# Group statistics of later batches: TensorE's sum over the partitions replaced by a block transpose, a ScalarE sum and a trip through memory

### What is the reference?

```python
def _gn(v, G=16, eps=1e-5):
    B_, H_, W_, C_ = v.shape
    g = v.reshape(B_, H_, W_, G, C_ // G)
    m = jnp.mean(g, axis=(1, 2, 4), keepdims=True)
    s = jnp.var(g, axis=(1, 2, 4), keepdims=True)
    return ((g - m) / jnp.sqrt(s + eps)).reshape(v.shape)

xf = x.reshape(b, c, n)                      # x is _gn(x) here
q = jnp.einsum('oc,bcn->bon', Wq, xf) + bq[None, :, None]
k = jnp.einsum('oc,bcn->bon', Wk, xf) + bk[None, :, None]
v = jnp.einsum('oc,bcn->bon', Wv, xf) + bv[None, :, None]
content_content = jnp.einsum('bci,bcj->bij', q, k)
rel = (rel_h + rel_w).reshape(c, n)
content_position = jnp.einsum('cp,bcj->bpj', rel, q)
attention = jax.nn.softmax(content_content + content_position, axis=-1)
out = jnp.einsum('bcj,bij->bci', v, attention)
# result: x + out
```

### Which lines change?

From batch 2 on no matmul takes the sum over the partitions. VectorE writes the 16 group sums of a partition into a 32-wide row of `part` (the rest is zero), turns each 32x32 block, and ScalarE sums along the free axis with `accum_out`, scaled by 1/COUNT, which leaves one value per group and block of 32 partitions. ScalarE's queue stores these 128 values to memory in pieces of 4 bytes and, a step later, reads them back to all partitions. VectorE then sums the four blocks. Steps: the mean of b+2 is summed and turned at step 3 (step 6 before), read back from step 4 and used at step 6; the variance of b+1 is summed at step 0 as before, read back from step 1 and used at step 2. The statistics leave the SLOTS, so the stage banks are used by u and v alone. The load of x for batch b+2 is issued ahead of batch b's moves of blocks and no longer behind its second pair.

```diff
-MIDDLE = {0: [("u", 2)], 1: [("u", 3), ("var", 1)], 2: [("v", 0)], 3: [("v", 1)],
-          4: [("v", 2)], 5: [("u", 0)], 6: [("u", 1)], 7: [("mean", 2), ("v", 3)]}
+MIDDLE = {0: [("u", 2)], 1: [("u", 3)], 2: [("v", 0)], 3: [("v", 1)],
+          4: [("v", 2)], 5: [("u", 0)], 6: [("u", 1)], 7: [("v", 3)]}
...
-        part = sb("part", [P, 2, GROUPS])
+        part = sb("part", [P, 2, Q32])
+        part_t = sb("part_t", [P, 2, Q32])
+        folded = sb("folded", [P, 2])
+        spill = sb("spill", [P, 2, Q32])
+        everywhere = sb("everywhere", [P, 2, P])
+        by_quad = nc.dram_tensor("by_quad", (2, P), F32).ap()
...
             def batch(b, z, first=False, load=True):
+                if load:
+                    load_front(b + 2, z)
                 move_pair(b, 0)
...
                 move_pair(b, 1)
                 if not first:
                     load_resid(b, 0)
-                if load:
-                    load_front(b + 2, z)
                 move_pair(b, 2)
...
                 dst = bank_of(which, part_of)[:, 0:GROUPS]
-                if not at_once(nb):
-                    mm = pe.matmul(dst, share[:], part[:, int(var), :], start=True, stop=True)
-                elif var:
+                if var:
...
+            def fold(nb, v):
+
+                act.wait_ge(part_turned[v], nb - 1)
+                act.activation(spill[:, v], part_t[:, v], ACT.Copy, scale=1.0 / COUNT, bias=EPS / P if v else 0.0,
+                               accum_out=folded[:, v:v + 1]).then_inc(fold_done[v], 1)
+                act.wait_ge(fold_done[v], nb - 1)
+                act.dma_start(by_quad[v:v + 1, :].rearrange("a (p b) -> (a p) b", b=1), folded[:, v:v + 1]).then_inc(fold_out[v], 16)
+
+            def spread_out(nb, v):
+
+                act.wait_ge(fold_out[v], nb * 16 - 16)
+                act.dma_start(everywhere[:, v], by_quad[v].partition_broadcast(P)).then_inc(fold_in[v], 16)
...
                     if s in (3, 4) and not last:
                         z_high(b + 1, (z + 1) % 2, s - 3, False)
+                    if s == 0 and not last:
+                        fold(b + 1, 1)
+                    if s == 1 and not last:
+                        spread_out(b + 1, 1)
+                    if s == 3 and part_of == "middle":
+                        fold(b + 2, 0)
+                    if s == 4 and part_of == "middle":
+                        spread_out(b + 2, 0)
...
+            def turn_part(nb, v):
+                dve.wait_ge(sumsq_done if v else sum_done, nb + 1 if v else summed(nb))
+                dve.transpose(part_t[:, v], part[:, v]).then_inc(part_turned[v], 1)
+
+            def over_quads(nb, v, dst, done):
+                dve.wait_ge(fold_in[v], nb * 16 - 16)
+                dve.tensor_reduce(dst[:], everywhere[:, v].rearrange("p (i g) -> p g i", i=QUADS)[:, 0:GROUPS], AX.X, ALU.add).then_inc(done, 1)
...
                     if s == 0 and not last:
                         sum_squares(b + 1)
+                        turn_part(b + 1, 1)
                     if s in (1, 5):
                         finish(b - 1, s // 4)
                     if s == 2 and not last:
-                        read_var(b, 1, part_of)
+                        over_quads(b + 1, 1, var_eps, var_done)
                     if s == 4 and not last:
                         z_low(b + 1, (z + 1) % 2, 0)
+                    if s == 3 and further:
+                        sum_x(b + 2, z)
+                        turn_part(b + 2, 0)
                     if s == 6 and further:
-                        sum_x(b + 2, z)
-                    if s == 7 and further:
-                        read_mean(b, 2, part_of)
+                        over_quads(b + 2, 0, mean, mean_done)
                         centre(b, 2, z, 0, part_of)
...
+            dve.memset(part[:], 0.0)
             for k in range(KC):
                 local_stats(0, k)
```

More of the change, by code:

```diff
@@ L20 @@
 AHEAD = [("mean", 0), ("var", 0), ("u", 0), ("u", 1)]
-MIDDLE = {0: [("u", 2)], 1: [("u", 3), ("var", 1)], 2: [("v", 0)], 3: [("v", 1)],
-          4: [("v", 2)], 5: [("u", 0)], 6: [("u", 1)], 7: [("mean", 2), ("v", 3)]}
+MIDDLE = {0: [("u", 2)], 1: [("u", 3)], 2: [("v", 0)], 3: [("v", 1)],
+          4: [("v", 2)], 5: [("u", 0)], 6: [("u", 1)], 7: [("v", 3)]}
 SLOTS = {"first": {0: [("mean", 1), ("u", 2), ("var", 1)], 1: [("u", 3)], 2: [("v", 0)], 3: [("v", 1)], 4: [("v", 2)],
-                   5: [("u", 0)], 6: [("u", 1)], 7: [("v", 3), ("mean", 2)]},
+                   5: [("u", 0)], 6: [("u", 1)], 7: [("v", 3)]},
          "middle": MIDDLE,
-         "late": {**MIDDLE, 7: [("v", 3)]},
+         "late": MIDDLE,
          "last": {0: [("u", 2)], 1: [("u", 3)], 2: [("v", 0)], 3: [("v", 1)], 4: [("v", 2)], 5: [], 6: [], 7: [("v", 3)]}}
@@ L166, in attention_block @@
         rstd_done = sem("rstd_done")
+        part_turned = [sem(f"part_turned{v}") for v in range(2)]
+        fold_done = [sem(f"fold_done{v}") for v in range(2)]
+        fold_out = [sem(f"fold_out{v}") for v in range(2)]
+        fold_in = [sem(f"fold_in{v}") for v in range(2)]
+        mean_done = sem("mean_done")
+        var_done = sem("var_done")
         z_scaled = [sem(f"z_scaled{k}") for k in range(KC)]
@@ L601, in first_batch @@
                         turned_high(0, s)
+                    if s == 5:
+                        fold(2, 0)
+                    if s == 6:
+                        spread_out(2, 0)
                 for k in range(KC):
@@ L665, in sum_x @@
                 dve.wait_ge(x_in, nb * 16 - 16)
-                dve.tensor_reduce(part[:, 0, :], grouped_sum_view(whole(front[:, z])), AX.XY, ALU.add).then_inc(sum_done, 1)
+                dve.tensor_reduce(part[:, 0, 0:GROUPS], grouped_sum_view(whole(front[:, z])), AX.XY, ALU.add).then_inc(sum_done, 1)
             def sum_squares(nb):
                 dve.wait_ge(squared, nb * KC - KC)
-                dve.tensor_reduce(part[:, 1, :], grouped_sum_view(whole(squares[:])), AX.XY, ALU.add).then_inc(sumsq_done, 1)
+                dve.tensor_reduce(part[:, 1, 0:GROUPS], grouped_sum_view(whole(squares[:])), AX.XY, ALU.add).then_inc(sumsq_done, 1)
+            def turn_part(nb, v):
[4 more added lines that the diff above has]
+                dve.tensor_reduce(dst[:], everywhere[:, v].rearrange("p (i g) -> p g i", i=QUADS)[:, 0:GROUPS], AX.X, ALU.add).then_inc(done, 1)
             def local_stats(nb, k):
@@ L699, in centre @@
             def centre(b, ahead, z, k, part_of):
-                dve.wait_ge(stage_read, stage_use(b, ("mean", ahead), part_of) + 1)
+                if at_once(b + ahead):
+                    dve.wait_ge(stage_read, stage_use(b, ("mean", ahead), part_of) + 1)
+                else:
+                    dve.wait_ge(mean_done, b + ahead - 1)
                 f = by_group(front[:, z, k, :])
@@ L833, in first_batch @@
                         z_low(1, 1, 0)
-                    if s == 7:
+                    if s == 5:
                         sum_x(2, 0)
+                        turn_part(2, 0)
                     if s in (3, 6, 7):
@@ L839, in first_batch @@
                 turned_low(0, 7)
-                read_mean(0, 2, "first")
+                over_quads(2, 0, mean, mean_done)
                 centre(0, 2, 0, 0, "first")
@@ L923, in centre @@
             def centre(b, ahead, z, part_of, k=1):
-                pool.wait_ge(stage_read, stage_use(b, ("mean", ahead), part_of) + 1)
+                if at_once(b + ahead):
+                    pool.wait_ge(stage_read, stage_use(b, ("mean", ahead), part_of) + 1)
+                else:
+                    pool.wait_ge(mean_done, b + ahead - 1)
                 f = by_group(front[:, z, k, :])
@@ L928, in scale_z @@
             def scale_z(b, ahead, z, part_of, blocks=range(KC)):
-                pool.wait_ge(stage_read, stage_use(b, ("var", ahead), part_of) + 1)
+                if at_once(b + ahead):
+                    pool.wait_ge(stage_read, stage_use(b, ("var", ahead), part_of) + 1)
+                else:
+                    pool.wait_ge(var_done, b + ahead - 1)
                 pool.tensor_tensor(rstd[:], var_eps[:], power[:], ALU.pow).then_inc(rstd_done, 1)
```

### What does the profiler show before the change?

The page is one execution under the profiler, slowest core; times in us unless marked ns, Lnnn a source line. Parts: engine busy times, 40 slices in busy tenths (PEclk is TensorE's granted clock), DMA queues, the critical chain, the costliest instruction groups (busy, mean ns, idle before and its releaser), DMA issues.

```text
span 1802.0 us, 25384 instructions
## 1 busy us (share of the span) xinstructions
PE 1784.6 (99%) x8668; PEld 1509.0 (84%) x8668; DVE 1484.7 (82%) x1651; ACT 1115.9 (62%) x1409; POOL 564.9 (31%) x292
## 2 busy tenths in 40 slices
PE   7999999999999999999999999999999999999999
PEld 6788888888888888888888888888888888888888
DVE  6888888888888888888888888888888888888866
ACT  3666666666666656666666666666666666666654
POOL 3233333232332333323333323233233333232310
PEclk8999999999999999999999999999999999999999
DMA  2565445555455554455454545544555445455445
GB/s 68 139 155 137 128 110 154 132 128 140 116 140 129 144 146 120 113 147 144 128 131 117 148 128 136 144 116 128 136 149 134 128 111 154 131 129 142 117 115 129
DMA packets 121078, 236.07 MB, mean 131 GB/s; under 512 B 14048, under 2 KB 14816, under 8 KB 121056
## 3 DMA queue, kind: packets, MB, share of 16 engines
q1 hardware_dynamic: 119968, 235.19, 51.2%
q10 hardware_dynamic: 1088, 0.59, 0.1%
HBM read 67.96 MB, written 33.55 MB: 56 GB/s over the span
## 4 chain that ended last, share of the span: by engine, by line
PE 97%; DVE 1%; issue 1%; POOL 0%; ACT 0%; DMA 0%; ACTq 0%; DVEq 0%; POOLq 0%
PE scores L407 38%; PE sums L429 13%; PE sums L431 12%; PE sums L430 12%; PE stage L388 3%; PE stage L390 3%; PE stage L389 3%; PE stage L373 3%; PE stage L375 3%; PE stage L374 3%; PE stage L352 0%; PE scores L465 0%; PE scores L467 0%; PE scores L466 0%; POOL rstd L930 0%
## 5 line engine op out<-in xcount | busy, mean ns | idle before, releaser
L774 DVE TENSOR_REDUCE neg_max<-scores 128x1 f32<-128x1024 f32 x256 | 312.9, 1222 | 152.1 <-PE scores L407 149.4
L759 DVE TENSOR_TENSOR pt_lo<-pt_raw,pt_hi 128x1024 fp32r<-128x1024 f32 x252 | 381.7, 1514 | 43.1 <-ACT pt_hi L558 40.0
L946 POOL TENSOR_TENSOR u_lo<-u_sum,u_hi 128x512 fp32r<-128x512 f32 x126 | 163.2, 1295 | 769.7 <-ACT u_hi L538 769.7
L429 PE MATMUL sums<-pt_hi,v_hi 128*128 128x512 f32 x1008 | 392.5, 389 | 1.0 <-DVE resid L785 0.8
L431 PE MATMUL sums<-pt_hi,v_lo 128*128 128x512 f32 x1008 | 392.2, 389 | 0.0
L430 PE MATMUL sums<-pt_lo,v_hi 128*128 128x512 f32 x1008 | 392.1, 389 | 0.0
L769 DVE STREAM_TRANSPOSE blocks<-probs 128x1024 f32<-128x1024 f32 x256 | 317.6, 1241 | 87.6 <-ACT probs L571 83.9
L571 ACT ACTIVATE probs<-probs,row_inv 128x1024 f32<-128x1024 f32 x256 | 295.5, 1154 | 128.5 <-DVE row_inv L779 128.5
L565 ACT ACTIVATE probs<-scores,neg_max 128x1024 f32<-128x1024 f32 x256 | 284.6, 1112 | 142.7 <-DVE neg_max L774 141.1
L407 PE MATMUL scores<-z_hi,u_hi 128*128 128x512 f32 x1024 | 321.1, 395 | 2.9 <-DVE z_lo L718 2.9
L407 PE MATMUL scores<-z_lo,u_hi 128*128 128x512 f32 x1024 | 317.4, 391 | 0.0
(11 more groups left out here) (77 smaller groups left out, 2272.2 us busy)
## 6 DMA issues: line engine op xcount, KB each, us to landing
pt_raw<-blocks SPq DMA_DIRECT2D x512, 256.0 KB, 4.7
resid<-in_x SPq DMA_DIRECT2D x64, 512.0 KB, 5.4
out<-resid SPq DMA_DIRECT2D x63, 512.0 KB, 5.3
front<-in_x SPq DMA_DIRECT2D x30, 1024.0 KB, 8.0
front<-in_x SPq DMA_DIRECT2D x4, 512.0 KB, 4.8
out<-resid SPq DMA_DIRECT2D x4, 128.0 KB, 2.0
wq_sb<-in_L_conv_Wq ACTq DMA_DIRECT2D x1, 256.0 KB, 3.0
wk_sb<-in_L_conv_Wk ACTq DMA_DIRECT2D x1, 256.0 KB, 3.9
```

The source lines that it names most:

```text
L429: pe.matmul(sums[:, c, :], v_hi[:, t, w], pt_hi[:, slot, j, :], start=(t == 0), stop=False)
L759: dve.tensor_tensor(lo, of_tiles(pt_raw[:, h], 2 * quarter), hi.bitcast(F32), ALU.subtract).then_inc(pt_lo_done, 1)
L774: dve.tensor_reduce(neg_max[:, s % 2:s % 2 + 1], scores[s % 2][:], AX.X, ALU.max, negate=True).then_inc(max_done, 1)
L946: pool.tensor_tensor(u_lo[:, m, at], u_sum[:, c % 2, :], u_hi[:, m, at].bitcast(F32), ALU.subtract).then_inc(u_ready, 1)
```

### What were the times without the change?

| | |
|---|---|
| time, median of 3 runs | 1801.38 us (1801.31 to 1801.56) |
| profiled execution | 1803.78 us, span 1802.0 us |
| granted TensorE clock, mean | 0.997 of full speed |
| PE busy | 1784.6 us (99%) |
| DVE (VectorE) busy | 1484.7 us (82%) |
| ACT (ScalarE) busy | 1115.9 us (62%) |
| POOL (GpSimd) busy | 564.9 us (31%) |
| DMA | mean 131 GB/s; x loads of 1 MB, median 8.0 us from issue to landing |

### What was predicted before the run?

The prediction took TensorE, busy 99% of the span with 97% of the chain, as the bound: 1801.4 - 13.8 = 1787.6 us, plus 0.4 us for small waits, gave 1788 us, range 1784 to 1806.

### Faster or slower?

Change in run time: +2.4%.

The changed kernel took 1843.99 us (median of 4 runs, 1839.50 to 1851.52) against 1801.45 us for the kernel before: a ratio of 1.024, 95% interval 1.020 to 1.0281. It is slower by 42.5 us. The profiled execution took 1839.98 us, its span is 1838.2 us, and the clock was 0.996 of full speed, as before (0.997).

What follows compares the result with a forecast made beforehand.

Steps and rivals of the forecast that it cites:

- The removed matmuls are worth 60 x 0.23 = 13.8 us: TensorE's stream from batch 2 on: one statistics matmul fewer per mean and per variance, 0.23 us each, 13.8 us gained.
- The sum over x in step 3 delays step 4 by about 1.3 us and takes it from a slack of 1.9 us: VectorE, steps 3 and 4: 2.29 us sum, 1.22 us idle; 1.3 us delay against 1.9 us slack before TensorE wants z_lo.
- About 0.6 us of slack is left, so TensorE keeps running: GpSimd's z_lo, second group of u0: about 0.6 us should remain before TensorE wants it, so TensorE would not wait.
- The strongest way to the other side: ScalarE's issues or delayed 4-byte round trips cost 1 us beyond the slack in 30 batches: 1818 us; slower: 0.16.
- The early x load is far from its use: Load of x, moved earlier into step 0: claimed to be far from its use; no cost given.

### Why was the prediction wrong?

The prediction said 1788 us (1784 to 1806), faster; measured were 1843.99 us against 1801.45, slower by 2.4%.

The main cause of the slowdown: the 0.5 KB stores of the statistics take about 8 us each and meet other transfers at two places of every batch. The mean's store goes out 0.6 us ahead of the second pair of moves (four transfers of 256 KB that bring turned scores to the partitions where the value product needs them), and these land after 9.8 us instead of 7.7 (medians). The variance's store queues behind the 1 MB load of x, lands after 8.3 us, and with its 4.5 us read-back closes a loop of VectorE, ScalarE and DMA that took 56.05 us in the batch read, more than a batch of the kernel before (55.28). Shown by runs: without the transfers the changed kernel took 1790.41 us; with all of them, but the x load and the mean's store at other times, 1794.90 us.

Point by point:

- *The removed matmuls are worth 60 x 0.23 = 13.8 us.* Right. Without the transfers and the waits for them the kernel was faster than before by 0.68% (0.51 to 0.84), about 12 us, and a batch took 54.81 us instead of 55.28, which is 2 x 0.23 us. Reading a small matmul's cost from the distance of starts in a dense stream is sound.
- *The sum over x in step 3 delays step 4 by about 1.3 us and takes it from a slack of 1.9 us.* The new order costs nothing: with it alone the kernel took 1803.75 us, ratio 1.0006 (0.9996 to 1.0016). The wait watched here, for GpSimd's z_lo, cost 3.7 us in the whole changed kernel.
- *About 0.6 us of slack is left, so TensorE keeps running.* This step failed. It was worked out for one path, through z_hi and z_lo, and the four new transfers of a batch stood in the sum at nothing and were priced only in the way to the other side; they and the waits for them cost 53.6 us (1843.99 against 1790.41 us without them). The path that broke is another: second pair of moves, ScalarE's pt_hi of step 5 (the high part of the tile that was moved), VectorE's pt_lo and its emptying of the sums, TensorE's value product of step 6. That path had a visible warning before the change. In the kernel before ScalarE idled 2.05 us ahead of pt_hi of step 5, and 57.8 us in 30 such waits (the two lines below). The profile puts them down to issue, but in 29 of 29 batches pt_hi started 0.07 us after the last move of the pair had landed, so ScalarE was already waiting for those moves. In the changed kernel the median of these waits is 4.1 us instead of 1.9. Adding to the kernel before (in the new order) nothing but the transpose, the ScalarE sum and the store of the mean's partial sums, a store that nobody reads, made it 1819.22 us, ratio 1.009 (1.0073 to 1.0107), with the pair landing after 9.7 us. ScalarE was not held by the store in that run, so its being held is not needed for a loss.

```profile
717.59 1.06 ACT L558 ACTIVATE pt_hi<-pt_raw 128x1024 fp32r<-128x1024 f32 x1 [2.05 <-issue]
...
L558 ACT ACTIVATE pt_hi<-pt_raw 128x1024 fp32r<-128x1024 f32 x252 | 264.2, 1049 | 58.9 <-issue 57.8
```

- *The early x load is far from its use.* True, and beside the point. A transfer has to be judged by what it shares the DMA engines with, not only by who reads it. Issued two steps earlier, ahead of the fourth pair of moves, it gave 34 us back: 1809.76 us. The variance's store then landed after 7.0 instead of 8.3 us, and a batch took 55.46 instead of 56.54 us.
- *The strongest way to the other side.* It named the round trip of 4-byte pieces held up behind the x load and the moves, at 1 us per batch, 1818 us, with a chance of 0.16. The place was nearly right and the size too small. The loss against the kernel without transfers, 53.6 us, is about 1.8 us in each of 30 batches. Half of the mechanism was turned round: what counted at the mean's store was that the moves behind it landed late. The store itself took 8.0 us there (median), and 7.5 us where it was issued behind the moves.

How the two meetings share the loss: going from the changed kernel, moving the x load gave 34 us, then moving the mean's chain one step gave 15 us, and 4.5 us are left against the kernel without transfers. In the other direction, the mean's trip alone, with both statistics matmuls kept on TensorE, cost about 23 us (1825.47 us, ratio 1.0121). The shares depend on the order in which they are taken, since the second pair of moves lies on the variance's loop too, so a late landing lengthens that loop.

Why a store in flight delays the moves is not settled, but the traces narrow it. Its volume is not the reason: in the run with the store that nobody reads, its 144 packets were through 1.0 us after its issue (median), took 0.8% of the DMA engines' time over 10 us, and it landed 5.4 to 8.2 us after the last of them. The packets of the moves and the load beside them held the engines for a median of 77% of 10 us and moved 1.43 MB, where without a store 64% were enough for 1.57 MB. The pair's last move landed 1.8 to 2.8 us after the store in all of 29 batches, while the store itself took 6.5 to 9.2 us. The long stretch between the last packet and the landing is the store's own: with the variance's store issued while hardly any other transfer ran, it still took 6.5 to 7.0 us.

The Trainium skill, "DMA: Bandwidth & Descriptors", section on queues, rings and completion order, says that a transfer's semaphore increment "lands only after every earlier write from that SDMA engine, across its queues". The trace agrees only in part. The pair's last move never landed before the store, but its first move did in 26 of the 29 batches. Increments held back do not account for packets that hold the engines longer either. The same page's section on the anatomy of one DMA puts the fixed cost of a transfer at about 2 us, for GpSimd's path; the stores measured here, from ScalarE's queue, took 6.4 us at the least, and the measurement decides. Whether larger pieces would land sooner was not tried.

### What carries over to other kernels?

Price every new transfer, however small, by a measured landing time of its own kind (direction and size of pieces), and then look at which transfers are in flight on either side of it. Taking work from the engine that is the limit gains only as long as no loop through the other engines and DMA is longer than its time per batch, so add up that loop for one batch with the new waits in it. Where small stores can't be avoided, issue them behind the large transfers in flight and well ahead of the next ones that somebody waits for. Here the x load was taken from in front of the variance's store, and the mean's store was put behind the second pair of moves instead of ahead of it: that alone turned 2.4% slower into 0.4% faster.

### What did the runs show of the hardware?

- A store of 128 pieces of 4 bytes to memory takes 6.4 to 9.6 us from issue to landing (median 8.3 in the changed kernel, 7.2 with the x load out of its way). With hardly any other transfer running it takes 6.5 to 7.0 us, and all of its packets are through 1.0 us after the issue. At the store issued at 1216.83 in the changed kernel no packet runs between 1221 and 1222, 4 to 5 us before its landing is seen.
- Such a store, with 0.8% of the DMA engines' time, delays 1 MB of moves on another queue issued 0.6 us later by about 2 us in the median, by under 1 us and over 2 us in turn from batch to batch (second pair of moves 9.5 to 9.8 us in four kernels with the store there, 7.5 to 7.7 us in the four that have no store or have it a step later).
- The read-back of 512 bytes to each of 128 partitions takes 4.5 us in the median.
